# Quad 0's pieces ahead of quad 1's score units, and contexts turned in the pieces' ring

**Profiler page.** How to read it: one execution, slowest core, us unless ns; L and a number is a source line. 1 busy time by engine, 2 the same in 40 slices (tenths; PEclk the granted TensorE clock), 3 DMA queues, 4 the chain that set the end, 5 groups by cost and what they waited for, 6 DMA issues and landing times. The chain is left out here.

```text
span 700.1 us, 10022 instructions; the slowest of 8 cores (690.2 to 700.1 us)
## 1 busy us (share of the span) xinstructions
PE 587.4 (84%) x3288; PEld 344.4 (49%) x3288; DVE 495.0 (71%) x1210; ACT 277.5 (40%) x611; POOL 239.9 (34%) x362
## 2 busy tenths in 40 slices
PE   2699543999999899989664997999999999898986
PEld 1466423989888878778410232333333333323433
DVE  2389998364555487987786985888888888504884
ACT  1142131404041521222210464676677667784221
POOL 0459860305160506555516131323232332334000
PEclk9899895999999999999855798999999999999988
DMA  8602105200000021237649995461707000000000
GB/s 172 229 1 90 60 1 123 81 1 0 1 1 1 1 61 47 74 120 160 181 119 161 160 252 81 66 95 30 122 16 107 2 1 3 3 1 1 0 1 30
DMA packets 46419, 46.55 MB, mean 66 GB/s; under 512 B 7712, under 2 KB 33184, under 8 KB 46368
## 3 DMA queue, kind: packets, MB, share of 16 engines
q1 hardware_dynamic: 43888, 44.74, 29.0%
q10 hardware_dynamic: 2480, 1.18, 0.7%
HBM read 34.70 MB, written 11.01 MB: 65 GB/s over the span
## 5 line engine op out<-in xcount | busy, mean ns | idle before, releaser
L1451 ACT ACTIVATE c_pt<-psum 128x512 f32<-128x512 f32 (+3 forms) x384 | 163.0, 493 | 98.5 <-PE psum L1571 96.9
L1428 POOL TENSOR_SCALAR_AFFINE_SELECT c_pt<-c_pt 128x128 f32<-128x128 f32 x256 | 72.1, 292 | 181.7 <-ACT c_pt L1451 176.9
L176 DVE CUSTOM_DVE_ANT_0 c_junk<-psum,mixed 128x512 bf16<-128x512 f32 (+2 forms) x232 | 108.3, 489 | 28.9 <-PE psum L167 28.5
L167 PE MATMUL psum<-ks,qs 96*128 96x512 bf16 (+3 forms) x288 | 93.0, 346 | 14.6 <-DMA vs<-v_scr 8.1
L179 DVE TENSOR_REDUCE row_mx<-psum 128x1 f32<-128x512 f32 x128 | 87.8, 686 | 16.7 <-PE psum L167 16.1
L1571 PE MATMUL psum<-qs,ks 99*128 99x512 bf16 (+3 forms) x288 | 82.3, 332 | 5.4 <-DMA qs<-c_mp 4.7
L1586 PE MATMUL psum<-c_pt,vs 128*32 128x512 f32 (+3 forms) x768 | 82.5, 502 | 2.9 <-ACT c_pt L1451 2.0
L1571 PEld LDWEIGHTS psum<-qs,ks 99*128 99x128 bf16 x288 | 26.5, 98 | 63.5 <-ACT c_pt L1451 40.7
L167 PEld LDWEIGHTS psum<-ks,qs 96*128 96x128 bf16 x288 | 28.6, 99 | 53.9 <-DVE row_mx L176 18.8
L957 POOL TENSOR_TENSOR b_room<-b_room 128x256 f32<-128x256 f32 x32 | 21.3, 669 | 97.2 <-ACT b_room L1021 97.2
L451 POOL TENSOR_TENSOR a_prod<-a_qkv 128x2048 f32<-128x2048 f32 x8 | 39.2, 4898 | 38.1 <-DVE a_qkv L355 38.1
(11 more groups left out here) (245 smaller groups left out, 1185.9 us busy)
## 6 DMA issues: line engine op xcount, KB each, us to landing
ks<-k_scr SPq DMA_DIRECT2D x36, 128.0 KB, 4.6
qs<-q_scr SPq DMA_DIRECT2D x36, 128.0 KB, 7.3
v_scr<-b_v SPq DMA_DIRECT2D x8, 512.0 KB, 3.1
vs<-v_scr SPq DMA_DIRECT2D x8, 512.0 KB, 9.7
stage<-in_w SPq DMA_DIRECT2D x6, 512.0 KB, 5.9
stage<-in_up SPq DMA_DIRECT2D x4, 512.0 KB, 10.8
stage<-in_down SPq DMA_DIRECT2D x4, 512.0 KB, 3.2
q_scr<-b_room SPq DMA_DIRECT2D x6, 256.0 KB, 3.1
```

The source lines that it names most:

```text
L167: return nc.tensor.matmul(psum_part[:, 0:hi - lo], q[0:KR, h, i * P:(i + 1) * P], k[0:KR, h, lo:hi], start=True, stop=True)
L176: return nc.vector.tensor_tensor_reduce(out=junk[:, 0:w], in0=psum_part[:, 0:w], in1=causal[:, 512 - w:512], scale=1.0, scalar=-3.4e38, op ...
L1428: nc.gpsimd.affine_select(out=blk, in_=blk, compare_op=ALU.is_ge, fill=0.0, base=0, pattern=[[1, P]], channel_multiplier=-1).then_inc(c_af, 1)
L1451: nc.scalar.activation(pt[:, p % (2 * QH), 0:w], psum[:, bank, 0:w], ACT.Exp, scale=SCALE3).then_inc(c_ex, 1)
```

**Old kernel.**

| | before |
|---|---|
| time, median of 3 (lowest, highest) | 698.86 us (697.65, 699.55) |
| profiled execution: its time | 701.81 us |
| profiled execution: span of the slowest core, core 0 | 700.1 us |
| spans of the eight cores | 690.2 to 700.1 us |
| TensorE busy | 587.4 us (84%) |
| VectorE busy | 495.0 us (71%) |
| ScalarE busy | 277.5 us (40%) |
| GpSimd busy | 239.9 us (34%) |

**Computes.**

```python
x = x + _layernorm(_L1_attn_ref(_layernorm(x, axis=-1), L1_attn_qkv_w, ...), axis=-1)

def _L1_attn_ref(hidden_states, qkv_w, qkv_b, out_w, out_b):
    qkv = hidden_states @ qkv_w + qkv_b
    q, k, v = np.split(qkv, 3, axis=-1)          # (b, s, 32, 16) each
    q, k = _rope(q, cos, sin), _rope(k, cos, sin)
    scores = np.einsum('bqhd,bkhd->bhqk', q, k) / sqrt(16)
    scores = scores + (1.0 - causal) * MASK_VAL
    probs = softmax(scores, axis=-1)
    ctx = np.einsum('bhqk,bkhd->bqhd', probs, v).reshape(b, s, e)
    return ctx @ out_w + out_b
```

**Patch.** Twelve units of quad 1 are no longer issued ahead of quad 0; they are now in quad 0's own interleaving, and no unit is issued before quad 0's second batch of pieces. Quad 0's peak rows are sent from ScalarE's queue, and its values are loaded before quad 1's loads. The context is turned into a bank of the pieces' ring; ScalarE copies it to a new tile `c_raw`, VectorE takes the reciprocals of its sums five units later, and GpSimd multiplies. The last context alone stays on VectorE. Banks for pieces and turns are now worked out by one list, `line_up`, that takes the bank which has been free longest; in the last quad the banks of the units join it.

```diff
+        RAW1 = 4
+        BEHIND = 5
...
-        FIRST = LATE + 1 + len(units(range(1)))
-        RING = len(units(range(QH))) + 3
+        AHEAD = len(units(range(1)))
+        FIRST = LATE + 1
+        RING = len(units(range(QH))) + 1
...
-                feed = [("unit", u) for u in units(range(1, QH))] + [("join", 0)]
+                feed = [("unit", u) for u in units(range(1 if behind else 0, QH))] + [("join", 0)]
...
-                    while feed and fed * pieces <= done * total * pace:
+                    while feed and (behind or m) and fed * pieces <= done * total * pace:
...
+        def line_up():
+
+            used = {bank: None for bank in PIECE_BANKS}
+            for n in range(QUADS):
+                if n == QUADS - 1:
+                    used.update({(before_step(n) + u) % SLOTS: "unit" for u in range(SLOTS)})
+                for what, a in schedule(*follows(n)):
+                    key = {"piece": ("piece", n, a), "turn": ("turn", n, a), "last turn": ("turn", n - 1, a)}.get(what)
+                    if key is None:
+                        continue
+                    bank = min(used, key=lambda b: used[b] if isinstance(used[b], int) else -1)
+                    line[key] = len(line_bank)
+                    line_before.append(used[bank])
+                    used[bank] = len(line_bank)
+                    line_bank.append(bank)
...
+                    load_values(0, 0)
                     load(1, 1)
-                    load_values(0, 0)
-                    peaks(0, 0)
...
+                            if m == RAW1 and n:
+                                scale(n - 1, 1)
+                        scale(n, 0)
...
+                    def scale(n, half):
+
+                        pool.wait_ge(c_rec, n * 2 + half + 1)
+                        from_ = raw[:, half, :, :, :]
...
+                        nc.gpsimd.tensor_tensor(to, from_[:, :, :, 0:HD],
+                                                rec[:, half, :].rearrange("p (t h o) -> p t h o", h=QH, o=1)
+                                                .broadcast_to([P, TILES // 2, QH, HD]), ALU.mult).then_inc(c_ctx, 1)
...
+                    def context(n, half):
+
+                        k = line["turn", n, half]
+                        act.wait_ge(c_sb, k + 1)
+                        if n:
+                            act.wait_ge(c_ctx, n * 2 + half - 1)
+                        c4 = psum[:, line_bank[k], :].rearrange("p (t h w) -> p t h w", h=QH, w=VW)
+                        nc.scalar.activation(raw[:, half, :, :, :], c4[:, :, :, 0:HD + 1],
+                                             ACT.Copy).then_inc(c_ex, 1)
...
+                    act.wait_ge(c_mp, 1)
+                    for j in range(N_PARTS):
+                        act.dma_start(quad0_q[KR + j:KR + j + 1, :, :].rearrange("o h s -> o (h s)"),
+                                      mp[:, j, :]).then_inc(c_mrow, 16)
...
+                    def invert(n, half):
+
+                        wait_apart(dve, c_ex, line["turn", n, half] + 1, passed_v)
+                        nc.vector.reciprocal(rec[:, half, :].rearrange("p (t h o) -> p t h o", h=QH, o=1),
+                                             raw[:, half, :, :, HD:HD + 1]).then_inc(c_rec, 1)
...
-                            elif what == "turn":
-                                context(pair, u % 2, a, slot, used)
...
+                                if what == "turn":
+                                    due.append((k + BEHIND, n, a))
...
-                    for k, unit in enumerate(units(range(1))):
-                        slot_max(unit, (LATE + 1 + k) % SLOTS, 1, LATE + 1 + k)
...
-                        pe.wait_ge(c_ac, read_before(step, used))
+                    def turned(n, half, bank):
+
                         pe.wait_ge(c_oe, n * 2 + (half + 1))
...
+                    def wait_bank(k):
+
+                        before = line_before[k]
+                        if before == "unit":
+                            pe.wait_ge(c_ac, before_step(QUADS - 1))
+                        elif before is not None:
+                            pe.wait_ge(c_ex, before + 1)
+                        return line_bank[k]
...
+                                    if n == 0 and k == 0:
+                                        pe.wait_ge(c_ld[1], LOADS * 16)
...
-                    pe.wait_ge(c_ld[1], LOADS * 16)
-                    for k, unit in enumerate(units(range(1))):
-                        score_unit(unit, (LATE + 1 + k) % SLOTS, 1, LATE + 1 + k)
                     pe.wait_ge(c_ld[0], LOADS * 16)
```

More of the change, by code:

```diff
@@ L1271, in layers @@
         LATE = len(units(range(QH)))
-        FIRST = LATE + 1 + len(units(range(1)))
-        RING = len(units(range(QH))) + 3
-        assert RING % SLOTS == 0
+        AHEAD = len(units(range(1)))
+        FIRST = LATE + 1
+        RING = len(units(range(QH))) + 1
         def schedule(ahead, beyond, behind=True):
@@ L1317, in layers, with follows, slot_of, before_step @@
         PIECE_BANKS = (3, 4, 5)
[L1318 to L1334, removed]
+        def follows(n):
+            return n < QUADS - 1, n < QUADS - 2, n > 0
+        def slot_of(n, k):
+            return (before_step(n) + k) % SLOTS
+        def before_step(n):
+            return n * RING + FIRST + (AHEAD if 0 < n < QUADS - 1 else 0)
+        TAIL = (QUADS - 1, 1)
+        line = {}
+        line_bank = []
+        line_before = []
+        def line_up():
[12 more added lines that the diff above has]
+                    line_bank.append(bank)
+        line_up()
+        def pieces_done(n, p):
+            return line["piece", n, p] + 1
         with ExitStack() as sc_:
@@ L1347, in layers @@
             ot = sb("c_ot", [P, S], stack=sc_)
-            rec = sb("c_rec", [P, 2, TILES // 2 * QH], stack=sc_)
+            rec = sb("c_rec", [P, 3, TILES // 2 * QH], stack=sc_)
+            raw = sb("c_raw", [P, 2, TILES // 2, QH, HD + 1], stack=sc_)
             c_ld = [sem(f"c_ld{u}") for u in range(4)]
@@ L1360, in layers @@
             c_oe = sem("c_oe")
+            c_ctx = sem("c_ctx")
+            c_tt = sem("c_tt")
+            c_rec = sem("c_rec")
             LOADS = STACKS + 1
@@ L1381, in peaks @@
                         sp.wait_ge(c_mp, n + 1)
-                        for j in range(3):
+                        for j in range(N_PARTS):
                             sp.dma_start(qs[u][KR + j:KR + j + 1, :, :].rearrange("o h s -> o (h s)"),
                                          mp[:, j, :]).then_inc(c_mrow, 16)
+                    load_values(0, 0)
                     load(1, 1)
-                    load_values(0, 0)
-                    peaks(0, 0)
                     for u in range(2, 4):
@@ L1425, in mask @@
                                 p = m * QH + h
-                                wait_apart(pool, c_ex, n * PIECES + (p + 1), passed_p)
+                                wait_apart(pool, c_ex, pieces_done(n, p), passed_p)
                                 blk = pt[:, p % (2 * QH), 0:P]
@@ L1430, in mask @@
                                 d += 1
+                            if m == RAW1 and n:
+                                scale(n - 1, 1)
+                        scale(n, 0)
                         assert d == DIAG
+                    def scale(n, half):
+                        pool.wait_ge(c_rec, n * 2 + half + 1)
+                        from_ = raw[:, half, :, :, :]
+                        to = ctx[:, n // 2, half * 4:half * 4 + 4, n % 2 * QH * HD:(n % 2 + 1) * QH * HD]\
+                            .rearrange("p t (h d) -> p t h d", d=HD)
+                        nc.gpsimd.tensor_tensor(to, from_[:, :, :, 0:HD],
+                                                rec[:, half, :].rearrange("p (t h o) -> p t h o", h=QH, o=1)
+                                                .broadcast_to([P, TILES // 2, QH, HD]), ALU.mult).then_inc(c_ctx, 1)
                     for n in range(0, QUADS):
@@ new lines, in exponentials @@
+                    def exponentials(n, p):
+                        m, h = divmod(p, QH)
+                        k = line["piece", n, p]
+                        w = span(*batches[m])[1]
+                        act.wait_ge(c_sb, k + 1)
+                        nc.scalar.activation(pt[:, p % (2 * QH), 0:w], psum[:, line_bank[k], 0:w], ACT.Exp,
+                                             scale=SCALE3).then_inc(c_ex, 1)
+                        if h == QH - 1:
+                            if m == 1 and n:
+                                contexts(n - 1, 1)
@@ L1454, in step @@
                             if m == HALF0 + 2:
                                 contexts(n, 0)
-                    step(0)
-                    for n in range(0, QUADS - 1):
-                        step(n + 1, n)
+                    act.wait_ge(c_mp, 1)
+                    for j in range(N_PARTS):
+                        act.dma_start(quad0_q[KR + j:KR + j + 1, :, :].rearrange("o h s -> o (h s)"),
```

(114 more changed lines are left out.)

**Forecast.** TensorE was taken to bound the attention stage, busy 38.6 of 40 us once it runs. The terms summed to -4.3 us, taken as -3.6 because gains overlap: 695.3 us, range 690 to 701.

**Outcome.** Change in run time: +1.1%.

The changed kernel took 706.8 us, median of four runs (704.84 to 707.54), against 698.49 us for the kernel before, median of four (one run more than ahead of the prediction); the ratio is 1.0114, with a 95% interval of 1.0088 to 1.0140. It is slower by 6 to 10 us. The profiled execution took 706.33 us (701.81 before), and the spans of its cores are 692.3 to 704.4 us.

What follows compares the result with a forecast made beforehand.

Steps and rivals of the forecast that it cites:

- five pieces would run in the idle time: Start of attention stage: five pieces run ahead of quad 1's first unit, peak rows no longer behind loads in SyncE's queue: -1.9 us.
- Values loaded ahead of quad 1's load: Start of attention stage: 0.52 MB of values at 151 GB/s delays the first unit from 384.1 to about 387.5: +3.4 us.
- Quad 1's wait for its peak rows: Start of quad 1: peak parts come later onto a nearly drained transfer backlog; most of TensorE's 3.84 us wait goes: -2.8 us.
- The clock after it: 420 to 460 us: granted clock of 0.91 loses about 3.6 us of work; a shorter wait brings half back: -1.8 us.
- Contexts off VectorE: Attention stage: TensorE's 2.5 us of waits for VectorE's context product vanish: -2 us.
- ScalarE's copies in the last quad: Last quad, ScalarE busy 9.3 of 10 us: two new 128x272 copies, about 0.4 us each, lengthen it: +0.8 us.
- The way to the other side: Quad 0: units 3.4 us later, VectorE becomes the limit, TensorE still waits for quad 1's peak rows: about 702 us; slower 0.18.

Runs made afterwards that it cites:

- the new start alone: Kernel before with no units ahead of quad 0, its values loaded first, peak rows on ScalarE's queue, contexts still on VectorE: 705.98 us, ratio 1.0083.

**Why the forecast of a gain was wrong.**

The forecast was 695.3 us, 3.6 us faster, from small gains over the second attention's stage; the kernel became 8.3 us slower (706.8 against 698.49 us).

The main cause of the measured outcome: the change took away the work that TensorE did while quad 0's peak rows were in flight, and it also made that flight longer. Before, twelve units of quad 1 ran in that time, in 5.7 us, and no piece waited for the rows; they landed 3.1 to 5.8 us behind their issue, and 8.9 to 10.5 us after the change (median of each core), now beside the loads of the next quads. After, the first piece has to wait 14.0 to 15.8 us on every core, TensorE idle, and the twelve units are still to be done. The run that shows it is the changed kernel with only the twelve units put back ahead: its ratio to the kernel before was 0.9973 (0.9921 to 1.0024), where the change as a whole had 1.0114 (1.0088 to 1.0140). The longer flight is the other part: with only the queue and the order of the transfers put back, and the units still moved, the ratio was 1.0061 (1.0013 to 1.0110), and the mean stage 259.7 us instead of 264.0. With the contexts' new path and the old start the ratio was 0.9983 and the stage 256.9 us, so the units alone cost 2.8 us of stage (5 us by the ratios), and the new transfers 4.3 (4) on top, but only where no units fill the time: with the units ahead and the new transfers the stage was 256.8 us.

**The step that failed: that five pieces would run in the idle time, because their peak rows no longer stood behind the loads.** It was worth -1.9 us in the sum. Its reason did not hold: before the change no load kept SyncE from issuing the rows. VectorE had them ready at 378.65 us and SyncE began to issue them at 378.68, after a wait for VectorE, and they landed in 5.6 us (median), sooner than later from ScalarE's queue. The waits of SyncE before, core 0, 366 to 400 us (total us, times, longest):

```profile
SPq L1383 <- DVE c_mp L1485: 2.6, 1, 2.6
```

What takes the time is the way from issue to landing. In the changed kernel, on core 0, the rows were issued on ScalarE's queue as soon as VectorE had them, at 382.47 us, but the first piece could not start before 393.88 us. The idle time that the forecast wanted to use was there, but the rows were not: before, it ended 7.53 us behind the turned maxima with the first unit, while even with the transfers as before and only the units moved, the first piece came at 10.57 us (means of eight cores). Another queue did not put them in front of the loads. With the loads of quads 2 and 3 held back, the same rows on the same queue landed in 4.8 us where they had taken 9.7 (medians), and the mean wait fell from 14.9 to 9.5 us. With the rows back on SyncE's queue, where they are issued ahead of those loads, it was 11.3 us. The Trainium skill says in "DMA: Bandwidth & Descriptors", section "Issuing engines are not separate DMA queues", that transfers issued by different engines run on the same 16 DMA engines and interleave, so that a second issuing engine only saves issue time. The trace agrees: on core 0 issuing took 1.9 us instead of 4.7 (on four cores SyncE had needed only 1.9 as well), and the first piece, which needs the rows, came no sooner: 15.25 us behind the turned maxima, against 11.64 with the rows back on SyncE's queue and the loads in the same order.

**What the sum left out: the units' place as filler.** It counted a later start of the units (+3.4 us) and set five early pieces against it, +1.5 us in all. But 5.7 us of work left an interval that the rows' flight keeps open anyway. The work of quad 0 ended, without quad 1's own wait, 43.9 us behind the turned maxima before (48.04 - 4.1) and 54.65 us after: +10.7 us, not +1.5. Of these, 1.9 are the later first piece, 5.7 the units, and some 3 are left. The lower clock is little of them. It came later (on core 0 granted 0.73 over 390 to 400 us before, 0.74 over 400 to 410 us after), but counted from TensorE's first instruction, in steps of 0.5 us, it lasted 10.3 us before and 11.2 after (means of eight cores), and 0.9 us more at half speed are some 0.5 us of work. TensorE's idle time in that stretch grew from 1.8 to 2.7 us (mean), on core 0 by waits for VectorE's maxima, 2.5 us against 1.1. The other 1.6 us stay open. "Rules for kernel authors" on the same page of the Trainium skill has it as a rule to issue a transfer early, compute, and wait for it late. The kernel before did that by its twelve units, and the runs agree: with the units ahead the order and queue of the transfers made no difference in all (stage 256.9 and 256.8 us), and without them 4.3 us (259.7 and 264.0). The first pair is equal by effects that cancel: with the new transfers the units start 3.1 us later and TensorE is idle for 0.8 us more behind them, but quad 1's wait of 2.8 us for its peak rows is gone, and the stretch behind it is 1.5 us shorter.

**Values loaded ahead of quad 1's load: +3.4 us, right in size, but not where it counted.** With the units ahead and the contexts' new path, the first unit came 9.97 us behind the turned maxima with the new transfers and 6.83 us with the old, +3.1 us. In the changed kernel no unit waited for that load at all; the peak rows came later still.

**Quad 1's wait for its peak rows: -2.8 us forecast, -4.1 measured,** the mean of the eight cores before; after, no core waits there. In another execution with the same transfers, the old start with the contexts' new path, the wait was 2.8 us, so the forecast is within what executions differ by. **The clock after it: -1.8 us forecast.** On core 0 the granted clock over 420 to 430 us rose from 0.66 to 1.00, and the stretch behind quad 1's first piece was 1.6 us shorter (212.9 to 211.3 us) with the new start alone. These gains are real, but in the changed kernel they come by the loss itself: quad 1's maxima are turned 10.5 us later, counted from quad 0's (48.5 against 38.0 us, means of eight cores), when the loads are nearly done.

**Contexts off VectorE: -2 us, borne out.** With the contexts' path alone the stretch behind quad 1's first piece became 2.0 us shorter (212.9 to 210.9), and TensorE's 2.5 us of waits for the context product, the same on all eight cores before, were gone. That run has the new list of banks too, so the share of each stays open. **ScalarE's copies in the last quad: +0.8 us, too much.** A copy of 128x272 took 0.40 us, as forecast, and from quad 7's peak parts to the last stage core 0 needed 31.06 us instead of 30.18. But that is one core: from quad 7's turned maxima to the last stage the mean of the eight cores grew by 0.4 us (31.43 to 31.80), and with the contexts' path alone by 0.1 (31.51).

**The way to the other side,** about 702 us, had the direction and not the cause: it took VectorE as the limit of quad 0, with units late by their load. On core 0 VectorE itself waited 14.4 us for the first unit, which stood behind the pieces and their peak rows, and quad 1 did not wait for its peak rows at all.

Left open: the mean stage grew by 3.1 us and the time by 6 to 10. A part of this is the execution of the kernel before that was profiled: at 701.81 us it was 3.3 us above that kernel's median, so the two profiled executions differ by 4.5 us and not by 8.3. In it the waits for loads were also longer than in the run with the same transfers and only the contexts' path changed (7.2 and 4.1 us against 6.5 and 2.8). The time is that of the slowest core, and one profiled execution of each kernel doesn't give the whole difference.

**What to carry to other kernels.**

Work that looks like a delay ahead of the critical chain may be what fills an unavoidable transfer time: before moving it, find what the next instruction would wait for without it, and when that lands. A small transfer on another engine's queue did not overtake the loads in flight here; issuing the large loads behind it (mean wait 11.3 us) or holding them back (9.5 us) shortened the 14.9 us, and keeping other work in front of the wait removed the loss. A start's cost is read up to the first instruction that the next phase needs, not at the first wait that disappears.

**What the runs showed of the hardware.**

Three transfers of 8 KB took 9.7 us to land (median) with the 2 MB loads of the next quads on another queue, 4.8 us with those loads held back. On SyncE's queue, ahead of those loads, they took 5.6 us in the kernel before. I had taken a queue of their own to be enough.

A cast on VectorE of 32x128, otherwise 0.21 to 0.31 us, took 1.63 us before and 2.38 us after in quad 0 on core 0, and ended both times within 0.1 us of the end of GpSimd's running memset (at 378.3 and 382.0 us). Profile of the tile `c_mp` after (durations in ns: least, median, most; first and last start):

```profile
L1542 DVE CAST c_mp<-c_mr x8: 214/314/2381, 379.7 to 612.3; 32x128 bf16<-32x128 f32 x8
```

It delays the peak rows by about 2 us. That the memset holds it is an inference from the times; it was not tried.
